# Seven block products instead of eight in the last stage's 2048-feature projections, with sets of 1024 tokens and a reordered start

## The chip, the cores and the metric

The kernel runs on one core of a Trainium2 chip. The metric is the device time of one execution in microseconds (us). The engines are TensorE (PE; its weight loads are listed as PEld), VectorE (DVE), ScalarE (ACT), GpSimd (POOL) and SyncE (SP), which only issues DMAs here. Each engine works through its own instructions in program order and waits on semaphores for the others.

## What is computed

Four layers follow one another on x, 32 sequences of 128 tokens with 512 features (4096 tokens in all):

```
x = layernorm(x) scaled, shifted by a condition                    # layer 0
u = up_w(rmsnorm(x)*scale); x = x + down_w(quantize(val*gelu(gate)))   # layer 1, FF = 2048
x = x + up(relu(down(x)))          # layer 2, matrices made per sequence
x = x + alpha_a * W_o(attention(ada_rmsnorm(x)))                   # layer 3, first half
u = ada_rmsnorm(x)                                                 # layer 3, second half
x = x + alpha_f * ((silu(u @ gate_w.T) * (u @ hidden_w.T)) @ out_w.T + out_b)
```

The last line is the one that the change rewrites: `gate_w` and `hidden_w` are 2048 x 512, `out_w` is 512 x 2048. All of it is float32 in and out. A float32 product is made of three matmuls of the 32-bit matmul type: each operand is split into a high part (a copy in the matmul type) and a low part (what is left), and high*high, high*low and low*high are added up in PSUM (`product3`, L133 to L137).

## The kernel before

The program has three parts, `phase_a` (layers 0 and 1), `phase_b` (layer 2 and attention) and `phase_c` (the feed-forward half of layer 3). Each part writes one function per engine; the order of the work on an engine is the order in which these functions issue it, and semaphores with fixed counts tie the engines together. There is no scheduler.

**phase_a** goes through the 32 sequences one by one, software pipelined: while sequence t is projected (L653 to L662, `up`, four blocks j of 24 matmuls), sequence t+1 is normalised and sequence t-1 is multiplied with the ternary `down` weights (L683 to L692). At the start SP issues the loads in a fixed order (L322 to L335: conditions, row weights, x of sequence 0, feature weights, four pieces `up_raw` of 2 MB of the up weights, two pieces of the down weights). The first sequence needs a row `shift` that is computed on the core, stored to DRAM by ACT (L452) and loaded back as a broadcast (L455 to L457); ACT splits the up weights (`weights_hi`, L385), DVE makes their low parts (`weights_lo`, L513). The mean of the absolute down weights is taken on DVE (`magnitude`, L486), then they are made ternary (`ternary`, L501).

**phase_b** does one sequence per round, and a round t works on sequences t+1, t, t-1 and t-2 at once. `LAST_ROUNDS` (L43) is 31: rounds 31, 32 and 33 are issued by `phase_c`, which puts its own first work between theirs (the `fill` arguments; L1483 to L1487 for ACT, L1556 to L1560 for DVE). POOL normalises the softmax there (L868) and adds the residual x3 (L893).

**phase_c** works in 8 groups of 512 tokens. The weights are stationary and the 512 tokens move. All 16 blocks j of 128 features of gate and hidden weights lie in SBUF, split, for the whole stage. For group t and block j (PE, L1578 to L1603):

- 12 matmuls into `b_gate` and 12 into `b_hid` (four pieces of 128 input features, three matmuls each);
- `down` for the block before (L1566): 12 matmuls into four banks `b_out`, with the 256 KB piece `d_raw` of `out_w` that SP has loaded (L1304), ACT has copied (`d_hi`, L1428) and POOL has subtracted (`d_lo`, L1384);
- ACT takes the silu out of `b_gate` (L1425), DVE multiplies with `b_hid` (`prod`, L1502), ACT copies (`s_hi`, L1433), DVE subtracts (`s_lo`, L1504).

At chosen blocks j, four per group, the next group's tokens are normalised, transposed on PE (L1601) and split. So each j alternates 24 matmuls of projection and 12 of `down` on PE.

## Time and profile before

| what | value |
|---|---|
| median of 3 runs | 2812.36 us (2810.52 to 2817.59) |
| the profiled execution's own time | 2810.86 us |
| its span, first to last instruction | 2809.0 us |
| mean granted TensorE clock | 0.982 of full speed |
| PE busy | 2702.0 us, 96% |
| DVE, ACT, POOL busy | 1228.1, 1027.9, 708.4 us |
| HBM read, written | 207.57 MB, 42.14 MB |

The span is from the first to the last instruction on the core; the execution's own time is 1.9 us longer. Busy time on PE is modelled and overlaps: a stream of matmuls is read better from how many start in a window than from how long one is said to last. The granted clock is the share of the full 2.4 GHz that PE was given; it has two levels here, 1.00 and 0.50.

### The profile page before, as it was taken

The page shows a single profiled execution, that of the slowest core. Times are in us where ns is not written, and L with a number is a line of the kernel's source. Part 1 is how long each engine was busy: PE and PEld are TensorE (multiplying, and loading weights), DVE is VectorE, ACT ScalarE, POOL GpSimd, SP SyncE. Part 2 cuts the span into 40 slices and gives each one's busy share as a digit, 9 for nine tenths or more (in the row PEclk, how much of TensorE's full clock was granted, in tenths as well). Part 3 has the DMA queues.
Part 4 walks back from the last instruction along what each step waited for, and adds up shares of the span by engine and source line. Part 5 has one row for each costly group of instructions (what it writes and reads, how often), then busy time and mean ns, then how long its engine had stood idle before and what let it go on. Part 6 is the DMA issues. An engine that isn't in the chain of part 4 may idle for free.

```text
span 2809.0 us, 36704 instructions
## 1 busy us (share of the span) xinstructions
PE 2702.0 (96%) x13296; PEld 2060.8 (73%) x13296; DVE 1228.1 (44%) x2035; ACT 1027.9 (37%) x1915; POOL 708.4 (25%) x698
## 2 busy tenths in 40 slices
...
GB/s 249 114 139 168 163 162 158 152 165 159 175 136 72 125 55 60 70 59 56 56 56 68 63 64 105 87 49 68 53 68 71 50 79 56 64 75 46 82 76 45
DMA packets 293235, 268.33 MB, mean 96 GB/s; under 512 B 210352, under 2 KB 210352, under 8 KB 291184
## 3 DMA queue, kind: packets, MB, share of 16 engines
...
q10 hardware_dynamic: 400, 0.72, 0.1%
...
HBM read 207.57 MB, written 42.14 MB: 89 GB/s over the span
## 4 chain that ended last, share of the span: by engine, by line
PE 83%; issue 6%; DVE 3%; POOL 3%; DMA 2%; ACT 2%; SPq 0%; POOLq 0%; ACTq 0%; DVEq 0%
PE bank L135 24%; PE bank L137 23%; PE bank L136 23%; PE bank L691 4%; PE bank L1104 3%; PE bank L679 2%; POOL b_prob L868 1%; PE bank L1142 1%; PE bank L1179 1%; DMA c_d_raw<-in_out_t 1%; PE bank L1164 1%; POOL b_x_bu L878 1%; PE bank L1601 1%; ACT b_prob_t L919 1%; DMA a_hq_t<-a_h_q 0%
## 5 line engine op out<-in xcount | busy, mean ns | idle before, releaser
L135 PE MATMUL bank<-a_up_hi,a_h_hi 128*128 128x512 f32 x1024 | 416.4, 407 | 8.6 <-DVE a_h_lo L541 3.7
L135 PE MATMUL bank<-c_u_hi,c_w_hi 128*128 128x512 f32 x1024 | 403.9, 394 | 0.0
L137 PE MATMUL bank<-a_up_hi,a_h_lo 128*128 128x512 f32 x1024 | 401.5, 392 | 0.0
L137 PE MATMUL bank<-c_u_hi,c_w_lo 128*128 128x512 f32 x1024 | 401.2, 392 | 0.0
L136 PE MATMUL bank<-c_u_lo,c_w_hi 128*128 128x512 f32 x1024 | 401.2, 392 | 0.0
L136 PE MATMUL bank<-a_up_lo,a_h_hi 128*128 128x512 f32 x1024 | 400.9, 392 | 0.0
L1502 DVE TENSOR_TENSOR c_prod<-bank,c_prod 128x512 f32<-128x512 f32 x128 | 88.5, 692 | 642.2 <-PE bank L137 642.2
L1384 POOL TENSOR_TENSOR c_d_lo<-c_d_raw,c_d_hi 128x512 fp32r<-128x512 f32 x128 | 164.5, 1286 | 780.3 <-ACT c_d_hi L1428 780.3
L523 DVE TENSOR_TENSOR a_hidden<-bank,a_hidden 128x512 f32<-128x512 f32 x128 | 88.5, 691 | 471.6 <-PE bank L137 471.6
L135 PEld LDWEIGHTS bank<-a_up_hi,a_h_hi 128*128 128x128 f32 x1024 | 193.6, 189 | 103.3 <-issue 53.7
L395 ACT ACTIVATE a_hidden<-bank 128x512 f32<-128x512 f32 x128 | 76.5, 598 | 438.5 <-PE bank L137 427.2
L1425 ACT ACTIVATE c_prod<-bank 128x512 f32<-128x512 f32 x128 | 76.5, 598 | 432.2 <-PE bank L137 431.2
L137 PEld LDWEIGHTS bank<-a_up_hi,a_h_lo 128*128 128x128 f32 x1024 | 193.6, 189 | 42.3
L137 PEld LDWEIGHTS bank<-c_u_hi,c_w_lo 128*128 128x128 f32 x1024 | 192.1, 188 | 43.8
L136 PEld LDWEIGHTS bank<-c_u_lo,c_w_hi 128*128 128x128 f32 x1024 | 192.3, 188 | 42.2
L135 PEld LDWEIGHTS bank<-c_u_hi,c_w_hi 128*128 128x128 f32 x1024 | 192.2, 188 | 42.1
L136 PEld LDWEIGHTS bank<-a_up_lo,a_h_hi 128*128 128x128 f32 x1024 | 193.7, 189 | 37.6
L136 PE MATMUL bank<-c_d_lo,c_s_hi 128*128 128x512 f32 x512 | 199.8, 390 | 0.0
L135 PE MATMUL bank<-c_d_hi,c_s_hi 128*128 128x512 f32 x512 | 199.6, 390 | 0.0
L137 PE MATMUL bank<-c_d_hi,c_s_lo 128*128 128x512 f32 x512 | 199.4, 389 | 0.0
L868 POOL TENSOR_TENSOR b_prob<-b_prob,b_inv 128x512 f32<-128x512 f32 x128 | 133.2, 1041 | 190.7 <-DVE b_inv L1042 190.6
L1433 ACT ACTIVATE c_s_hi<-c_prod 128x512 fp32r<-128x512 f32 x128 | 80.6, 630 | 242.2 <-DVE c_prod L1502 242.2
...
## 6 DMA issues: line engine op xcount, KB each, us to landing
a_ring<-in_gen_t SPq DMA_DIRECT2D x128, 512.0 KB, 4.5
c_d_raw<-in_out_t SPq DMA_DIRECT2D x128, 256.0 KB, 2.8
gen_dram<-a_stage SPq DMA_DIRECT2D x128, 128.0 KB, 5.0
a_x<-in_x SPq DMA_DIRECT2D x32, 256.0 KB, 4.3
a_raw_up_raw<-in_up_t SPq DMA_DIRECT2D x4, 2048.0 KB, 19.9
x_dram<-a_x SPq DMA_DIRECT2D x32, 256.0 KB, 3.1
...
```

The costliest lines, as they stand in the source:

```text
L135: nc.tensor.matmul(out, a[0], b[0], start=first, stop=False)
L136: nc.tensor.matmul(out, a[0], b[1], start=False, stop=False)
L137: return nc.tensor.matmul(out, a[1], b[0], start=False, stop=last)
L395: nc.scalar.activation(hidden[:, j * 512:(j + 1) * 512], gate_bank[j % 2][:, :], ACT.Gelu)\
L523: nc.vector.tensor_tensor(part, val_bank[j % 2][:, :], part, ALU.mult).then_inc(s["hid"], 1)
L691: done = nc.tensor.matmul(y_bank[:, :], hq_t[:, f, :], g.down_q[:, f, :], start=(f == 0), stop=(f == Q - 1))
L868: nc.gpsimd.tensor_tensor(prob[c % 2][:, :, :], prob[c % 2][:, :, :], inv[c % 2][:, :].unsqueeze(2).to_broadcast([P, HC, P]), ALU.mult)\
L1104: last = nc.tensor.transpose(dst[:, c * P:(c + 1) * P], src[:, c * P:(c + 1) * P], g.ident[:, :])
L1384: nc.gpsimd.tensor_tensor(d_lo[j % 2][:, :], d_raw[j % 2][:, :], d_hi[j % 2][:, :].bitcast(F32), ALU.subtract).then_inc(s["d_lo"], 1)
L1425: nc.scalar.activation(prod[:, :], b_gate[:, :], ACT.Silu).then_inc(s["silu"], 1)
L1433: nc.scalar.activation(s_hi[j % 2][:, :], prod[:, :], ACT.Copy).then_inc(s["s_hi"], 1)
L1502: nc.vector.tensor_tensor(prod[:, :], b_hid[:, :], prod[:, :], ALU.mult).then_inc(s["prod"], 1)
```

## The change

phase_c is written anew. The tokens go in 4 sets of 1024 (two halves of 512). For a block j the gate and hidden weights (2 x 128 features) by the two halves of the input features (2 x 256) form a 2 x 2 block matrix A, the input features by the token halves a 2 x 2 block matrix B. The product A*B is made with seven block products instead of eight (the scheme of Winograd and Strassen): sums of blocks are formed first, S1 to S4 of the weights and T1 to T4 of the tokens, and products are added up in PSUM and from PSUM copies. A block product is 6 matmuls (256 input features, three matmuls per 128). Beside it:

- The sums S of the weights are made by POOL in the first set (`combine_w`, four instructions of 128 x 256 per block), split by ACT and DVE (128 x 1792 each), stored to DRAM (2 x 0.9 MB per block) and loaded back in sets 1 to 3, two blocks in SBUF at a time.
- One set has 16 blocks j of projection with the `down` of the first token half between them (`down(k - 1)` for j > 0), and then 17 `down` in a row: the last of the first half and 16 of the second half, whose `s2` tiles were kept.
- `LAST_ROUNDS` is 29: five rounds of phase_b are issued by phase_c. The 8 sequences of set 0 are squared in rounds 29 and 30, transposed and adapted in round 31 (the new `extra` calls), summed and split in round 32; the first weights are split at the end of round 32 and, on DVE, after round 33.
- In phase_a, up weights 1 to 3 are loaded only when the first `shift` has landed; ACT splits piece 1 before the first square; DVE does the rows before the conditions and h_lo before the second weights_lo; `magnitude` moves from DVE to ACT; the mean and the ternary weights move behind `multiply(1, 1)`; the PE matmul that adds up the sums moves behind `up(1, 1)`. An unused identity in bf16 goes.

The core of the diff (line numbers of the changed kernel are used where the text speaks of it):

```diff
-LAST_ROUNDS = NT - 1
+LAST_ROUNDS = NT - 3
# phase_a, SP
-        for j in range(2):
-            sp.dma_start(up_raw[:, j, :, :, :], a["up_t"][j, :, :, :, :]).then_inc(g.landed[j], 16)
-        load_x(Tile(0, 1))
-        for j in range(2, J):
+        for j in range(J):
+            if j == 1:
+                load_x(Tile(0, 1))
+                sp.wait_ge(s_shift[0], 16)
             sp.dma_start(up_raw[:, j, :, :, :], a["up_t"][j, :, :, :, :]).then_inc(g.landed[j], 16)
# phase_a, ACT
+        def magnitude(k):
+            act.wait_ge(g.parts[k], 16)
+            nc.scalar.activation(g.down_q[...], down_raw[k % 2][...], ACT.Abs, accum_out=w_sum[:, k:k + 1])
...
+            if t.i in (0, 1):
+                magnitude(2 * t.i)
+            if t.i == 1:
+                magnitude(3)
...
+        weights_hi(1)
         run(body, -1)
# phase_a, DVE
-            if t.i == 1:
-                ternary(0)
             multiply(t, 0)
             if t.i == 0:
                 weights_lo(3)
+            multiply(t, 1)
             if t.i == 1:
+                mean()
+                dve.wait_ge(s_wq, 4)
+                dequantize(p)
+                ternary(0)
                 ternary(1)
# phase_c, POOL
+        def combine_w(j):
+            pool.wait_ge(s_raw, 48 * (j + 1))
+            for n, (to, x, y, op) in enumerate(((S1, A21, A22, ALU.add), (S2, S1, A11, ALU.subtract),
+                                                (S3, A11, A21, ALU.subtract), (S4, A12, S2, ALU.subtract))):
+                if n in (1, 3):
+                    pool.wait_ge(s["sw"], 4 * j + n)
+                nc.gpsimd.tensor_tensor(wf[:, to, :], wf[:, x, :], wf[:, y, :], op).then_inc(s["sw"], 1)
...
+                if j:
+                    second(u - 1)          # s2 = silu(gate, second half) * hidden
+                down_lo(k)
+                if e == 0 and j + 1 < Q:
+                    combine_w(j + 1)
...
+                if 5 <= j < 9:
+                    residual(2 * e, j - 5) # four instructions of 128 x 256
# phase_c, ACT, one block j of set e
+                if j:
+                    hidden_hi(k - 1)
+                copy(u, 0, p1s)
+                if more and 1 <= j <= 8:
+                    square(8 * (e + 1) + j - 1, junk[:, :])
+                if j:
+                    silu(u - 1, g2, "c12", "silu2")
+                copy(u, 1, u2s)
+                silu(u, g1, "c11", "silu1")
+                if more and 2 <= j <= 9:
+                    adapt(8 * (e + 1) + j - 2)
+                copy(u, 2, u3s)
+                if e == 0 and j + 1 < Q:
+                    weights_hi(j + 1)
+                if more and 1 <= j <= 8:
+                    normalize(8 * (e + 1) + j - 1)
+                down_hi(k + 1)
# phase_c, PE
+        def term(u, m, n, to, first):
+            for c in range(2):
+                pairs = ((w_hi, u_hi), (w_hi, u_lo), (w_lo, u_hi))
+                for i, (w, x) in enumerate(pairs):
+                    done = nc.tensor.matmul(to[:, :], w[u % 2][:, m, part], x[n][:, c, :], ...)
...
+                if u:
+                    pe.wait_ge(s["prod"], u)
+                term(u, A11, B11, b_x, True).then_inc(s["xz"], 1)      # T1
+                term(u, A12, B21, b_z, True).then_inc(s["xz"], 1)      # T2
+                if e + 1 < SETS and 2 <= j <= 9:
+                    transpose(8 * (e + 1) + j - 2)
+                pe.wait_ge(s["cp"], 3 * u + 1)
+                term(u, S2, T2, b_x, False).then_inc(s["xz"], 1)       # T3
+                term(u, S1, T1, b_y, True).then_inc(s["y"], 1)         # T4
+                pe.wait_ge(s["cp"], 3 * u + 2)
+                term(u, S3, T3, b_x, False).then_inc(s["xz"], 1)       # T5
+                if j:
+                    down(k - 1)
+                pe.wait_ge(s["cp"], 3 * u + 3)
+                term(u, A22, T4, b_x, False).then_inc(s["xz"], 1)      # T6
+                pe.wait_ge(s["c22"], u + 1)
+                term(u, S4, B22, b_y, False).then_inc(s["y"], 1)       # T7
+            for j in range(Q - 1, 2 * Q):
+                down(2 * Q * e + j)
```

In the text the seven products of one block are called T1 to T7 in the order in which PE issues them, as marked above; `b_x`, `b_y` and `b_z` are one PSUM bank each, and the next block uses the same three. `copy` n of ACT (L1531) takes `b_x` out to SBUF after T1, T3 and T5; DVE adds banks and copies (`add_gate1`, `add_hidden2`, `add_gate2`) and multiplies (`multiply`).

**DVE within a group, before.** The place is one block j in the middle of the stage (`c_prod` is gate times hidden, `c_y` an output tile, `c_u_lo` a low part of the next tokens):

```order
L1536 TENSOR_TENSOR c_u_lo_12313<-c_ada,c_u_hi_12312 128x4x128 [waits c_s_u_hi]
L1502 TENSOR_TENSOR c_prod<-bank,c_prod 128x512 [waits c_s_silu,c_s_hid]
L1504 TENSOR_TENSOR c_s_lo_12316<-c_prod,c_s_hi_12314 128x512 [waits c_s_s_hi]
L1529 TENSOR_TENSOR c_y_12338<-c_y_12338,c_alpha_12344 128x512 [waits c_s_yb,c_res0]
L1531 TENSOR_TENSOR c_y_12338<-c_y_12338,c_x_res_12342 128x512 [waits c_s_ya]
```

**DVE within set 0, now.** One block j (`c_g` are gate halves, `c_s_2` a kept tile, `c_w_lo` the low weights of the next block):

```order
L1649 TENSOR_TENSOR c_s_lo_11717<-c_g_11710,c_s_hi_11715 128x512 [waits c_s_s_hi]
L1657 TENSOR_TENSOR c_g_11710<-bank,c_p1s 128x512 [waits c_s_cp,c_s_s_lo,c_s_xz]
L1662 TENSOR_TENSOR c_s_2_11730<-bank,c_u3s 128x512 [waits c_s_cp,c_s_y]
L1643 TENSOR_TENSOR c_w_lo_11725<-c_wf,c_w_hi_11723 128x1792 [waits c_s_w_hi]
L1667 TENSOR_TENSOR c_g_11710<-bank,c_g_11710 128x512 [waits c_s_silu1,c_s_xz]
L1674 TENSOR_TENSOR c_g_11711<-bank,c_u2s 128x512 [waits c_s_s2,c_s_cp,c_s_y]
```

The weights' low part now stands directly ahead of the `multiply` (L1667) on which T1 of the next block waits; in sets 1 to 3 that row is absent.

**DVE at the end of the 16 blocks of a set, now** (the last block's `multiply`, then the first `down` of the row of 17; `c_al` are the output tiles):

```order
L1667 TENSOR_TENSOR c_g_11710<-bank,c_g_11710 128x512 [waits c_s_silu1,c_s_xz]
L1674 TENSOR_TENSOR c_g_11711<-bank,c_u2s 128x512 [waits c_s_s2,c_s_cp,c_s_y]
L1649 TENSOR_TENSOR c_s_lo_11717<-c_g_11710,c_s_hi_11715 128x512 [waits c_s_s_hi]
L1649 TENSOR_TENSOR c_s_lo_11716<-c_s_0_11728,c_s_hi_11714 128x512 [waits c_s_s_hi]
L1679 TENSOR_TENSOR c_al_11751<-bank,c_al_11751 128x512 [waits c_s_rb,c_s_out]
L1679 TENSOR_TENSOR c_al_11752<-bank,c_al_11752 128x512 [waits c_s_rb,c_s_out]
L1679 TENSOR_TENSOR c_al_11753<-bank,c_al_11753 128x512 [waits c_s_rb,c_s_out]
L1679 TENSOR_TENSOR c_al_11754<-bank,c_al_11754 128x512 [waits c_s_rb,c_s_out]
L1649 TENSOR_TENSOR c_s_lo_11717<-c_s_1_11729,c_s_hi_11715 128x512 [waits c_s_s_hi]
L1683 TENSOR_TENSOR c_al_11751<-c_al_11751,c_res_11718 128x512 [waits c_s_ya]
```

The low part that `down(15)` needs (third row) stands behind an addition that waits for T7 of the last block; before, nothing of that kind stood between two rows L1502 and L1504.

**ACT at the start of phase_a, before** (`a_up_hi` is a piece of the up weights, `a_x_n` the first sequence, normalised):

```order
L452 DMA row_dram<-a_early_row_out 32x3x512
L387 ACTIVATE a_up_hi<-a_raw_up_raw 128x4096
L456 DMA a_shift_72<-row_dram 128x512
L456 DMA a_shift_73<-row_dram 128x512
L420 ACTIVATE a_x_n,a_stats_76<-a_x_0_62 128x512
L387 ACTIVATE a_up_hi<-a_raw_up_raw 128x4096
L430 ACTIVATE a_x_n<-a_x_0_62,a_stats_76 128x512
L440 ACTIVATE a_h_hi_66<-bank,keep_cond_f 128x128 x4
```

**and now:**

```order
L464 DMA row_dram<-a_early_row_out 32x3x512
L388 ACTIVATE a_up_hi<-a_raw_up_raw 128x4096
L468 DMA a_shift_72<-row_dram 128x512
L468 DMA a_shift_73<-row_dram 128x512
L388 ACTIVATE a_up_hi<-a_raw_up_raw 128x4096
L426 ACTIVATE a_x_n,a_stats_76<-a_x_0_61 128x512
L434 ACTIVATE a_x_n<-a_x_0_61,a_stats_76 128x512
L448 ACTIVATE a_h_hi_66<-bank,keep_cond_f 128x128 x4
```

The second piece of the weights moved ahead of the first square.

## Rows read from the trace of the kernel before

**Rows 1.** The page: busy time, share of the span, instructions, of PE.
```profile
PE 2702.0 (96%) x13296; PEld 2060.8 (73%) x13296; DVE 1228.1 (44%) x2035; ACT 1027.9 (37%) x1915; POOL 708.4 (25%) x698
```

**Rows 2.** Windows: length, busy PE, PEld, DVE, ACT, POOL, then granted clock, DMA share, GB/s.
```profile
0.00:45.90 45.90, 12.46 (x46) 8.39 (x46) 9.89 (x12) 11.54 (x9) 7.01 (x18) 0.66 0.83 323
...
1692.00:1727.20 35.20, 22.70 (x115) 15.45 (x113) 16.36 (x28) 15.77 (x33) 8.07 (x7) 0.67 0.07 23
...
1727.20:2799.90 1072.70, 1071.76 (x4721) 874.40 (x4719) 280.44 (x384) 331.10 (x623) 219.37 (x193) 1.00 0.21 69
```

**Rows 3.** Waits of PE: waited for, us in total, times, longest.
```profile
PE bank L669 <- ACT a_x_n L430: 25.1, 1, 25.1
```

**Rows 4.** Timeline near the end: start, duration, engine, line, out<-in, idle before and releaser.
```profile
2786.12 0.39 PE L135 MATMUL bank<-c_d_hi,c_s_hi 128*128 128x512 f32 x1
...
2786.32 0.69 DVE L1502 TENSOR_TENSOR c_prod<-bank,c_prod 128x512 f32<-128x512 f32 x1 [4.75 <-PE bank L137]
...
2787.05 0.63 ACT L1433 ACTIVATE c_s_hi<-c_prod 128x512 fp32r<-128x512 f32 x1 [1.78 <-DVE c_prod L1502]
...
2787.71 0.69 DVE L1504 TENSOR_TENSOR c_s_lo<-c_prod,c_s_hi 128x512 fp32r<-128x512 f32 x1 [0.70 <-ACT c_s_hi L1433]
```

**Rows 5.** Groups of instructions: busy us, mean ns of one, idle before.
```profile
L1425 ACT ACTIVATE c_prod<-bank 128x512 f32<-128x512 f32 x128 | 76.5, 598 | 432.2 <-PE bank L137 431.2 <-DVE c_s_lo L1504 1.0
L1384 POOL TENSOR_TENSOR c_d_lo<-c_d_raw,c_d_hi 128x512 fp32r<-128x512 f32 x128 | 164.5, 1286 | 780.3 <-ACT c_d_hi L1428 780.3
L859 POOL TENSOR_TENSOR b_first_adapter<-b_first_adapter,b_late_base 128x1024 f32<-128x1024 f32 x16 | 38.6, 2415 | 54.6 <-DMA b_first_adapter<-gen_dram 54.5
L1494 DVE TENSOR_TENSOR c_w_lo<-c_raw_w_raw,c_w_hi 128x1024 fp32r<-128x1024 f32 x16 | 19.5, 1218 | 0.0
L1011 DVE TENSOR_TENSOR b_wt_lo<-b_raw_wt_raw,b_wt_hi 128x2048 fp32r<-128x2048 f32 x4 | 9.0, 2289 | 8.3 <-ACT b_wt_hi L906 8.3
L1415 ACT ACTIVATE c_w_hi<-c_raw_w_raw 128x1024 fp32r<-128x1024 f32 x16 | 16.7, 1049 | 1.2 <-DMA c_raw_w_raw<-in_ffn_w 1.2
L906 ACT ACTIVATE b_wt_hi<-b_raw_wt_raw 128x2048 fp32r<-128x2048 f32 x4 | 7.4, 1896 | 0.0
```

**Rows 6.** Timeline: a POOL and a DVE instruction that overlap.
```profile
2311.73 1.28 POOL L1384 TENSOR_TENSOR c_d_lo<-c_d_raw,c_d_hi 128x512 fp32r<-128x512 f32 x1 [6.19 <-ACT c_d_hi L1428]
...
2312.21 1.36 DVE L1504 TENSOR_TENSOR c_s_lo<-c_prod,c_s_hi 128x512 fp32r<-128x512 f32 x1 [1.45 <-ACT c_s_hi L1433]
```

**Rows 7.** Two stops of PE in the timeline, and windows at them (columns as rows 2).
```profile
72.19 0.55 PE L135 MATMUL bank<-a_up_hi,a_h_hi 128*128 128x512 f32 x1 [2.20 <-DVE a_up_lo L516]
...
72.20:75.60 3.40, 3.40 (x9) 2.70 (x10) 3.37 (x4) 0.00 (x0) 0.00 (x0) 0.54 0.00 0
...
1013.30 0.63 PE L1104 MATMUL bank<-keep_ident,b_first_x 128*128 128x128 f32 x4 [1.69 <-ACT b_ada L982]
...
1011.00:1014.00 3.00, 1.31 (x9) 1.07 (x10) 1.54 (x3) 2.69 (x7) 2.38 (x2) 1.00 0.00 0
```

**Rows 8.** Timeline of the start.
```profile
24.70 0.40 ACTq L452 DMA_DIRECT2D row_dram<-a_early_row_out  x1
...
39.68 1.26 POOL L374 TENSOR_TENSOR a_x<-a_x,a_shift 128x512 f32<-128x512 f32 x1 [13.21 <-DMA a_shift<-row_dram]
...
41.60 3.60 ACT L387 ACTIVATE a_up_hi<-a_raw_up_raw 128x4096 fp32r<-128x4096 f32 x1
...
49.58 1.12 DVE L541 SCALAR_TENSOR_TENSOR a_h_lo<-bank,keep_cond_f,a_h_hi 128x128 fp32r<-128x128 f32 x4
...
50.75 0.79 PE L135 MATMUL bank<-a_up_hi,a_h_hi 128*128 128x512 f32 x1 [3.71 <-DVE a_h_lo L541]
```

**Rows 9.** DMA: issues with KB and median us to landing (first 2 MB piece; out_w pieces); a window.
```profile
a_raw_up_raw<-in_up_t SPq DMA_DIRECT2D x1, 2048.0 KB, 13.6
...
c_d_raw<-in_out_t SPq DMA_DIRECT2D x128, 256.0 KB, 2.8
...
14.00:38.00 24.00, 6.87 (x35) 6.73 (x34) 8.54 (x10) 3.62 (x1) 2.74 (x3) 0.51 1.00 422
```

More of the change, by code:

```diff
@@ new lines, in phase_c @@
+    b_out = (bank[1], bank[5], bank[6], bank[7])
+    A11, A12, A22, S1, S2, S3, S4, A21 = range(8)
+    B11, B21, B22, T1, T2, T3, T4 = range(7)
+    order = (B11, T1, B21, T2, B22, T3, T4)
+    source = {B11: uf[0], B21: uf[2], B22: uf[3], T1: tm, T2: tm, T3: uf[1], T4: tm}
+    rounds = [Tile(0, t) for t in range(LAST_ROUNDS, NT + 2)]
+    s_in, in_left, s_raw = g.a_again, 16, sem("c_raw")
+    s_w, w_left, s_kept, kept_left = g.a_x, 16 * NT // 2, g.a_shift, 16 * NT // 2
+    s_down, s_outb = [sem("c_down0"), sem("c_down1")], sem("c_outb")
@@ new lines, in store @@
+        def store(h, q):
+            sp.wait_ge(s["yx"], 4 * h + q + 1)
+            sp.dma_start(out[h * 4 + q, :, :], al[q][:, :]).then_inc(s_stored[q], 16)
+        for n in range(2):
+            sp.wait_ge(last.stored[n], 16 * 4)
+        sp.wait_ge(last.s["adp"], 1)
+        for n in range(2):
+            load_x(n)
+        last.sync(rounds[0], lambda: [load_x(n) for n in range(2, 6)])
+        last.sync(rounds[1], lambda: [load_x(n) for n in range(6, 10)])
+        for n in range(10, 14):
+            load_x(n)
@@ L1328, in _ @@
+        sp.wait_ge(last.s["v_ps"], NT)
+        load_raw(0)
+        for n in range(14, 16):
+            load_x(n)
+        for t in rounds[2:]:
             last.sync(t)
         sp.wait_ge(last.s["x3"], NT)
-        sp.dma_start(d_raw[0][:, :], a["out_t"][0, :, :]).then_inc(s_down[0], 16)
-        for j in range(2, 5):
-            load_weights(j)
+        load_down(0)
+        load_raw(1)
+        keep_w(0)
+        sp.dma_start(out_b[:, :], a["rows"][4:5, :].to_broadcast([P, D])).then_inc(s_outb, 16)
@@ new lines, in _ @@
+        last.gpsimd(rounds[0], lambda: [rstd(i) for i in range(4)])
+        last.gpsimd(rounds[1], lambda: [rstd(i) for i in range(4, 8)])
+        last.gpsimd(rounds[2])
+        last.gpsimd(rounds[3], lambda: combine_w(0))
+        last.gpsimd(rounds[4])
+        for e in range(SETS):
+            for j in range(Q):
+                u, k = Q * e + j, 2 * Q * e + j
+                if j:
[3 more added lines that the diff above has]
+                    combine_w(j + 1)
+                if e + 1 < SETS and 1 <= j <= 8:
+                    rstd(8 * (e + 1) + j - 1)
+                if 5 <= j < 9:
+                    residual(2 * e, j - 5)
+            for j in range(Q):
+                down_lo(2 * Q * e + Q + j)
+                if j == 0:
+                    second(Q * e + Q - 1)
+                if 9 <= j < 13:
+                    residual(2 * e + 1, j - 9)
@@ new lines, in _ @@
+        last.vector(rounds[3], first_combos)
+        dve.wait_ge(last.s["score"], (NT - 1) * C)
+        last.vector(rounds[4])
+        weights_lo(0)
+        dve.wait_ge(last.s["x3"], NT)
+        for n in range(2):
+            dve.wait_ge(last.stored[n], 16 * NT // 2)
+        for e in range(SETS):
+            more = e + 1 < SETS
+            for j in range(Q):
+                u, k = Q * e + j, 2 * Q * e + j
+                if j:
+                    hidden_lo(k - 1)
+                if e and j == 0:
+                    for q in range(4):
+                        scale(2 * e - 1, q)
+                    for q in range(4):
+                        finish(2 * e - 1, q)
+                add_gate1(u)
+                add_hidden2(u)
+                if e == 0 and j + 1 < Q:
+                    weights_lo(j + 1)
+                multiply(u)
+                add_gate2(u)
+            hidden_lo(2 * Q * e + Q - 1)
+            hidden_lo(2 * Q * e + Q)
+            for j in range(Q):
+                k = 2 * Q * e + Q + j
+                if j:
+                    hidden_lo(k)
+                if j == 0:
+                    for q in range(4):
+                        scale(2 * e, q)
+                if j == 1:
+                    for q in range(4):
+                        finish(2 * e, q)
+                if more and 2 <= j < 13:
+                    combos(e + 1, j - 2)
```

785 lines of the change are left out of this document (405 added, 380 removed).

## The prediction, made before the changed kernel ran

> **What bounds it now.** I read the page first, then windows over the stages, PE's waits, and timelines where the change sets in. TensorE is busy for 96% of the span, VectorE for 44%, ScalarE 37%, GpSimd 25% [rows 1]: the time is what PE issues, plus its stops. The windows say where the stops are [rows 2]. In the feed-forward stage from 1727.2 us on, PE is busy for 1071.76 of 1072.7 us at full clock: it never waits, and each matmul there is paid for. 4608 of its 4721 instructions are matmuls of 512 columns (the rest transposes), so at 1072.7/4721 = 0.227 us per instruction and a little more for the long ones I take 0.23 us per matmul. The two other places that the change touches are not full: in the 35.2 us ahead of that stage PE is busy for 22.7 at a mean clock of 0.67, and in the first 45.9 us for 12.46 [rows 2], mostly in one wait of 25.1 us for the first normalised sequence [rows 3].
>
> So the change takes work away where PE is full, and puts PE in the way of other engines' hand-offs there. I take the sum part by part.
>
> **Matmuls removed.** Before, 8 groups x 16 blocks x 24 = 3072 projection matmuls; now 4 sets x 16 x 42 = 2688. 384 x 0.23 = -88.3 us. Set 0's transposes move into rounds of the stage before: 16 instructions of about 0.1 us go from here, -1.7. **-90.0.**
>
> **Hand-offs in the loop.** A product is 6 matmuls, 6 x 0.23 = 1.38 us, a `down` 12 x 0.23 = 2.76, a block 7 x 1.38 + 2.76 = 12.4. T3 waits for ACT's copy after T1, T5 for that after T3, T6 for that after T5. In the timeline DVE starts 0.20 us after the next matmul does, an ACT instruction starts 0.04 behind its DVE source, and DVE's additions last 0.69 [rows 4]; taking a bank out lasts 598 ns on ACT [rows 5]. A copy needs 0.20 + 0.60 = 0.8, under the 1.38 of T2 or T4 that lies in between; before T6 a `down` lies. The `multiply` that the next T1 waits for has T7 to hide in (1.38 against 0.20 + 0.69). No stop. The reloaded weights are 1.83 MB per block; at the 422 GB/s of a full stretch [rows 9] that is 4.3 us, plus 2.8 for a landing, 7 under 12.4. **0.**
>
> **Seams of the sets.** Where the cover is missing, the same durations stand open. The low part that `down(15)` needs now stands behind an addition that waits for T7: 0.2 + 0.69 + 0.04 + 0.69 = 1.7. `down(16)` waits for the first bank to be scaled: 1.0. `down(18)` stands behind four `finish` on DVE: 0.8. T6 of a set's first block has no `down` before it: its copy queues behind the silu, 0.9. That is 4.4 per set, four times: **+17.6.**
>
> **Set 0's weights.** Now one chain per block runs through POOL: silu2, `second` and `down_lo` (1.29 each), four sums of 128x256, the ACT split, DVE's low part, `multiply`, T1. No row shows 256 columns on POOL. From 1286 ns at 512 and 2415 at 1024 columns [rows 5] a straight line gives 1.286 - 0.565 = 0.72 each; the upper bound is no gain from the smaller size, 1.29. The 1792 columns lie between rows on ACT (1049 and 1896) and DVE (1218 and 2289) [rows 5]: 1.69 and 2.02. With T1 and its silu (1.38 + 0.2 + 1.2) and six hops of 0.04: 2.8 + 2.6 + 2.9 + 1.69 + 2.02 + 0.69 + 0.25 = 13.0, and 13.15 with one more wait, against PE's 12.4: 0.75 on each of ten blocks, 7.5. In blocks 5 to 8 POOL's residual (4 x 0.72 = 2.9) falls beside DVE's low part, and where a POOL and a DVE instruction overlap, the DVE one lasted 1.36 instead of 0.69 and ended 0.56 after POOL's: it stood still until POOL's was over [rows 6]. No row shows DVE against four POOL instructions in succession; I take it to stand for all of them, 4 x 2.9 = 11.6. **+19**; below, 0 (the sums run ahead of need), above, +51 (0.57 more for each of four sums in 14 blocks).
>
> The Trainium skill ("SBUF — State Buffer", "Who interferes with whom") calls the port pair that VectorE and GpSimd share an exclusive lock, held for one whole instruction. Rows 6 agree for one instruction; by the rule DVE would get in after the first of the four, the residual would cost 0.72 in place of 2.9 per block, and this term would be about 10 and the time 2779.
>
> **The row of 17 `down`.** Each step has 2.76 us, and a pair of `d_raw` pieces has 5.5: landing 2.8 [rows 9], ACT copy 0.63, POOL 1.29 make 4.7. That fits barely, and ahead of the pieces stand eight residual loads (2 MB, 4.9 us at 422 GB/s) and the next weights on SP's queue. I take two to three us per set, **+10** (0 if the queue is ahead; 30 if a piece is late as often as twice a set by the 4 to 5 us). Then POOL's `down_lo` overlaps DVE's `hidden_lo` in the steps as in rows 6: 0.1 x 17 x 4 less what hides, **+5** (up to 12).
>
> **Rounds 29 to 33.** They have PE gaps now (0.67 of the clock, 22.7 of 35.2 busy [rows 2]), and get more of ACT and DVE. Round 31: eight transposes and adapts in lockstep, one us beyond what is hidden each, +8. Round 32: 11 DVE sums and splits of 128x1024 at 1.22 (13.4 us) and 7 ACT copies at 1.05 [rows 5] in the gaps of the softmax chain; I charge +8. The end: the first weights' low part (2.02) behind the last output of round 33, and ACT queued behind a store, +5. Squares +2. **+23**; between +8 (gaps take most) and +40 (all of it on the path).
>
> **The start.** Now only 2 MB of up weights lie ahead of the row store, issued at 24.70, whose load held POOL's first addition until 39.68 [rows 8]; with the queues empty I expect it to land at about 25. But ACT now splits piece 1 ahead of the first square, and piece 1 is only requested then: 2 MB at 422 GB/s = 5.0, plus 2.5 to land, plus the 3.60 of the split [rows 8], plus the same work up to the first matmul: 41.5 instead of 50.75 [rows 8], -9. `magnitude` on ACT then stands before the next squares, and I give back 2. **-7** (-14 to +3).
>
> **At nothing:** the removed identity (nothing on PE's path), the last block's end (same outputs after the last matmul), `mean` and the ternary weights behind `multiply(1, 1)`: the sum matmul moves behind `up(1, 1)` with them; the 24 matmuls of that block hide 24 x 0.23 = 5.5 us of DVE's work, and without that cover PE would stop for up to as long.
>
> **Sum:** -90.0 + 17.6 + 19 + 10 + 5 + 23 - 7 = -22.4. Against the profiled execution's own 2810.86, which is 1.5 below the median of 2812.36, that is 2788.4; I say **2788**. A measurement of this kernel can tell 0.3%, 8.4 us, from no change: faster is below about 2804, slower above 2821.
>
> **Rivals.**
>
> *Hand-offs hidden.* The stops in seams, set 0 and transition are costed one by one as if nothing ran ahead. If PE's queue and the gaps of the rounds take two thirds of them, some +18 is left of the 67 (17.6 + 19 + 10 + 5 + 23 = 74.6, less 7): 2811 - 90 + 18 = **2739**. For it: PE never waits today though the same hand-offs exist [rows 2, 4]. Against it: the new waits stand directly in PE's order. Chance 0.22.
>
> *The clock falls at the new stops; ends slower.* A stop of 2.20 us at 72.19 was followed by 3.4 us in which 9 matmuls started at a clock of 0.54; at 0.23 it would be 14.8, so some 1.3 us were lost. A stop of 1.69 us at 1013.30 was followed by full clock [rows 7]. If blocks stop for longer than that once each, 64 x 1.3 = +85 comes on top: 2788 + 85 = **2873**. It decides from 22.4/1.3 = 17 falls on, which set 0 and two a set would give. For it: my stops in set 0's four residual blocks (2.9) are longer than 2.20. Against it: most of mine are 0.8 to 1.7. The Trainium skill ("TensorE: Matmul & The Clock Gate", "A second HAM failure mode: psum-queue depth-cycling") says that a kernel that cycled PSUM banks in each iteration idled briefly so often that the clock swung between its levels; that would be this rival, and the row at 1013.30 speaks against it so far. Chance 0.10.
>
> *POOL's chain dearer.* If 256 columns cost 1.29 on POOL, set 0 is +51 instead of +19: 2788 + 32 = **2820**, no change that can be measured. Rows 6 overlap speaks for it, the slope between 512 and 1024 columns against. Chance 0.13.
>
> **Numbers.** Forecast 0.55, with a range of its own of 2765 to 2808 (transition and tails from their lower to their upper bounds, not all at once). Below 2730 and above 2826 I leave out no more than 0.2: the clock rival and the extremes. Faster: forecast 0.55 less 0.04 above 2804, the first rival 0.22, and a little of the third, 0.75. Same: most of the third and that edge, 0.13. Slower: the clock and the third's upper end, 0.12.
>
> **What would show it.** In the profile after, the feed-forward stage has 384 matmuls less. Right: its clock stays at 1.00; four gaps per set near the last block and the first T6, of 0.8 to 1.7 us; in set 0 gaps at T1 with VectorE's `multiply` as releaser, about 2.9 in blocks 5 to 8; gaps at `down` released by POOL's `d_lo` in the rows of 17; the rounds 31 to 33 longer by some 20 us; a first up matmul near 41.5. Wrong: no gap at T1 in set 0 (POOL ran ahead), PEclk digits below 9 beyond 1727 us (clock rival), `combine_w` rows of 1.29 us (POOL rival), or a first up matmul later than 50.75, which would mean that piece 1 was the price of the early shift.

## The result: slower, 2847.5 us, and the profile after

The changed kernel takes 2847.5 us (median of four runs, 2846.45 to 2848.28) against 2811.4 us for the kernel before (four runs, 2810.22 to 2817.59); the ratio is 1.0124, 95% interval 1.0112 to 1.0136, so it is 1.2% slower. The forecast was 2788, with 2765 to 2808 around it and 2730 and 2826 as outer bounds: the result lies above them all, and a gain had been forecast. The profiled span is 2844.6 instead of 2809.0 us, 35.6 more.

The page of the changed kernel: busy time, the clock in 40 slices, and the chain that ended last.

```profile
PE 2661.7 (94%) x12881; PEld 2000.1 (70%) x12912; DVE 1364.8 (48%) x2147; ACT 1159.7 (41%) x2107; POOL 933.6 (33%) x945
...
PEclk7999999999999999999999997999999999999999
...
PE 74%; POOL 8%; issue 6%; DVE 4%; ACT 3%; DMA 3%; SPq 1%; POOLq 0%; DVEq 0%; ACTq 0%
PE bank L1759 18%; PE bank L136 15%; PE bank L138 14%; PE bank L137 14%; PE bank L696 4%; PE bank L1127 3%; PE bank L684 2%; POOL c_d_lo L1439 1%; POOL c_bias L1454 1%; POOL c_wf L1435 1%; PE bank L1165 1%; POOL c_res L1458 1%; DMA c_d_raw<-in_out_t 1%; PE bank L1205 1%; POOL b_prob L875 1%
```

PE is busy for 40 us less than before [rows 1], but the span grew: stops of PE ate it. Two names on the chain are new, `c_bias` and `c_res`, GpSimd's residual. Windows over the stages tell where (length, PE, PEld, DVE, ACT, POOL busy, granted clock, DMA share, GB/s): the hand-over, set 0's 16 blocks and its row of 17 `down`, the same of set 1, and of set 3.

```profile
1706.30:1748.30 42.00, 18.95 (x102) 12.12 (x102) 27.65 (x32) 15.47 (x22) 14.52 (x12) 0.71 0.06 19
1748.30:1969.70 221.40, 209.37 (x884) 164.78 (x884) 84.28 (x95) 112.64 (x186) 108.56 (x125) 0.98 0.61 220
1969.70:2035.00 65.30, 53.97 (x204) 40.40 (x205) 41.84 (x35) 25.02 (x40) 40.58 (x33) 0.92 0.45 145
2035.00:2238.90 203.90, 201.85 (x885) 163.11 (x883) 58.63 (x88) 86.52 (x169) 56.34 (x63) 1.00 0.49 181
2238.90:2304.30 65.40, 53.85 (x204) 40.52 (x205) 41.32 (x35) 25.03 (x40) 40.61 (x33) 0.92 0.43 144
...
2573.10:2773.60 200.50, 198.46 (x853) 159.92 (x851) 58.63 (x88) 65.60 (x113) 50.72 (x47) 1.00 0.46 167
2773.60:2835.50 61.90, 51.24 (x204) 38.41 (x204) 26.55 (x24) 17.73 (x32) 34.26 (x32) 0.97 0.35 107
```

In sets 1 to 3 a block of 54 matmuls without a transpose takes 12.555 us, 0.2325 per matmul, with no stop: the seven products work as planned. But 204 matmuls in a row of 17 `down` take 65.3, 65.4, 64.9 and 61.9 us, where 17 steps of 2.79 are 47.4. The waits of PE over the whole stage (waited for, us in total, times, longest) name who held it:

```profile
PE bank L136 <- DVE c_s_lo L1649: 25.3, 12, 4.9
PE bank L136 <- POOL c_d_lo L1439: 21.7, 12, 3.8
PE bank L1759 <- DVE c_g L1667: 8.1, 13, 2.4
PE bank L136 <- DVE c_al L1679: 3.5, 4, 0.9
PE bank L1759 <- DVE c_w_lo L1643: 2.9, 1, 2.9
PE bank L1759 <- ACT c_u3s L1531: 2.7, 4, 0.7
```

The first two rows, 47 us, all wait for the operands of a `down` (L136); 7.9 of them are the seams' stops of 1.38 and 0.59, once a set each. The terms of the prediction beside what this trace shows:

| term | forecast | measured | from |
|---|---|---|---|
| matmuls and transposes | -90.0 | -80.2 | 4224 x 0.2325 + 24 groups of transposes x 0.43, against 1072.6 |
| hand-offs in the loop | 0 | +1.3 | rest of the blocks' time |
| seams (1.38 + 0.88 + 0.59 + 0.69 per set) | +17.6 | +14.2 | stops of PE |
| set 0 | +19 | +17.5 | 221.4 - 203.9 |
| rows of 17 without their seams | +15 | **+61.9** | 257.5 - 68 x 2.79 - 5.9 |
| rounds 29 to 33 | +23 | +27.3 | last up matmul to first product: 788.8 against 761.5 |
| start | -7 | -6.3 | last up matmul at 959.5 instead of 965.8 |
| sum | -22.4 | +35.7 | span: +35.6 |

All but one are within 10 us of the forecast. The one is the row of 17.

### The profile page after: what moved, and what is told of

It is laid out like the page before. It is cut to its first block, busy times and chain, and to the rows that moved or that the text cites. A ratio compares the mean times of both kernels' runs of the same rounds, so it can differ in the third digit from the quotient of the medians.

```text
span 2844.6 us, 36391 instructions
## 1 busy us (share of the span) xinstructions
PE 2661.7 (94%) x12881; PEld 2000.1 (70%) x12912; DVE 1364.8 (48%) x2147; ACT 1159.7 (41%) x2107; POOL 933.6 (33%) x945
## 4 chain that ended last, share of the span: by engine, by line
PE 74%; POOL 8%; issue 6%; DVE 4%; ACT 3%; DMA 3%; SPq 1%; POOLq 0%; DVEq 0%; ACTq 0%
PE bank L1759 18%; PE bank L136 15%; PE bank L138 14%; PE bank L137 14%; PE bank L696 4%; PE bank L1127 3%; PE bank L684 2%; POOL c_d_lo L1439 1%; POOL c_bias L1454 1%; POOL c_wf L1435 1%; PE bank L1165 1%; POOL c_res L1458 1%; DMA c_d_raw<-in_out_t 1%; PE bank L1205 1%; POOL b_prob L875 1%
## 5 line engine op out<-in xcount | busy, mean ns | idle before, releaser
L136 PE MATMUL bank<-a_up_hi,a_h_hi 128*128 128x512 f32 x1024 | 416.9, 407 | 5.0 <-DVE a_up_lo L524 2.6
L1759 PE MATMUL bank<-c_u_hi,c_w_hi 128*128 128x512 f32 x896 | 358.4, 400 | 15.6 <-DVE c_g L1667 8.1
L1759 PE MATMUL bank<-c_u_lo,c_w_hi 128*128 128x512 f32 x896 | 354.5, 396 | 0.0
L1759 PE MATMUL bank<-c_u_hi,c_w_lo 128*128 128x512 f32 x896 | 354.5, 396 | 0.0
L136 PEld LDWEIGHTS bank<-a_up_hi,a_h_hi 128*128 128x128 f32 x1024 | 193.9, 189 | 99.5 <-issue 53.7
L136 PE MATMUL bank<-c_d_hi,c_s_hi 128*128 128x512 f32 x512 | 212.1, 414 | 50.6 <-DVE c_s_lo L1649 25.3
L1444 POOL TENSOR_TENSOR c_s<-c_s,c_g 128x512 f32<-128x512 f32 x64 | 83.0, 1297 | 529.0 <-ACT c_g L1535 529.0
L1759 PEld LDWEIGHTS bank<-c_u_hi,c_w_hi 128*128 128x128 f32 x896 | 169.2, 189 | 62.1 <-DVE c_w_lo L1643 10.3
L366 POOL TENSOR_TENSOR a_stats<-a_stats,keep_small 128x1 f32<-128x1 f32 x32 | 10.5, 327 | 575.9 <-DVE a_stats L578 575.8
L1759 PEld LDWEIGHTS bank<-c_u_hi,c_w_lo 128*128 128x128 f32 x896 | 169.3, 189 | 39.8
L1759 PEld LDWEIGHTS bank<-c_u_lo,c_w_hi 128*128 128x128 f32 x896 | 169.6, 189 | 37.7
L1541 ACT ACTIVATE c_d_hi<-c_d_raw 128x512 fp32r<-128x512 f32 x128 | 80.7, 630 | 263.5 <-PE bank L138 221.0
```

Of the source, the lines that this page charges most:

```text
L136: nc.tensor.matmul(out, a[0], b[0], start=first, stop=False)
L1444: nc.gpsimd.tensor_tensor(s2[u % Q][:, :], s2[u % Q][:, :], g2[:, :], ALU.mult).then_inc(s["s2"], 1)
L1541: nc.scalar.activation(d_hi[k % 2][:, :], d_raw[k % 2][:, :], ACT.Copy).then_inc(s["d_hi"], 1)
L1759: done = nc.tensor.matmul(to[:, :], w[u % 2][:, m, part], x[n][:, c, :], start=first and c + i == 0, stop=c == 1 and i == 2, skip_group_ch ...
```

## Reading the row of 17

The steps of set 0's row (one `down` each, first to seventeenth), start to start, are 3.94, 2.87, 3.54, 2.89, 2.87, 2.89, 2.87, 3.14, **7.14, 5.26**, 3.02, **6.84, 4.98, 4.46**, 2.86, 2.86 and 2.88 us; sets 1 and 2 have the same pattern, and set 3 has 7.82 and 4.25, then three of 4.45 to 4.46. Two places, then. At the first (step 9), SP's queue in the timeline shows the loads of the residual, the first of eight and the last, and behind them the `out_w` pieces; ACT's copy of the first of those comes next:

```profile
1988.47 0.43 SPq L1351 DMA_DIRECT2D c_res<-x_dram  x1
...
1991.79 0.71 SPq L1352 DMA_DIRECT2D c_al<-row_dram  x1
1992.54 35.34 SPq L1345 DMA_DIRECT2D c_d_raw<-in_out_t  x9
...
1999.28 0.63 ACT L1541 ACTIVATE c_d_hi<-c_d_raw 128x512 fp32r<-128x512 f32 x1 [5.08 <-DMA c_d_raw<-in_out_t]
...
2001.86 0.79 PE L136 MATMUL bank<-c_d_hi,c_s_hi 128*128 128x512 f32 x1 [4.08 <-DVE c_s_lo L1649]
```

The piece asked for at 1992.54 reached ACT 6.7 us later, where the median was 2.8 [rows 9], and PE stood for 4.08 us. At the second place (steps 11 to 14) POOL has no idle time at all:

```profile
2004.04 2.85 POOL L1454 TENSOR_TENSOR c_bias<-c_al,c_out_b 128x256 f32<-128x256 f32 x2
2006.86 1.43 POOL L1458 TENSOR_TENSOR c_res<-c_res,c_bias 128x256 f32<-128x256 f32 x2
2008.24 1.29 POOL L1439 TENSOR_TENSOR c_d_lo<-c_d_raw,c_d_hi 128x512 fp32r<-128x512 f32 x1
2009.49 2.87 POOL L1454 TENSOR_TENSOR c_bias<-c_al,c_out_b 128x256 f32<-128x256 f32 x2
2012.33 2.84 POOL L1458 TENSOR_TENSOR c_res<-c_res,c_bias 128x256 f32<-128x256 f32 x2
2015.13 1.71 POOL L1439 TENSOR_TENSOR c_d_lo<-c_d_raw,c_d_hi 128x512 fp32r<-128x512 f32 x1
...
2016.99 0.48 PE L136 MATMUL bank<-c_d_hi,c_s_hi 128*128 128x512 f32 x1 [3.77 <-POOL c_d_lo L1439]
```

Between two `d_lo` stand four residual instructions: 2 x 0.72 + 2 x 0.72 = 2.9 us alone, and twice that where DVE's sums and splits for the next tokens ("sums" below) run beside them (2.85 for two instead of 1.43). With `d_lo`'s 1.29 that is 4.2 to 7 us for a step that PE does in 2.8. The clock falls behind both stops, as windows around them show (columns as above):

```profile
1998.00:2006.00 8.00, 4.14 (x10) 3.27 (x11) 5.54 (x4) 3.14 (x5) 5.30 (x4) 0.64 0.28 93
2006.00:2013.00 7.00, 6.91 (x28) 5.10 (x26) 4.74 (x5) 4.21 (x6) 7.00 (x7) 0.92 0.16 47
2013.00:2022.00 9.00, 4.83 (x14) 3.39 (x13) 4.92 (x3) 1.48 (x3) 9.00 (x9) 0.81 0.11 29
```

So the theory had two causes in the row, POOL's residual and the loads ahead of the pieces, with half clock behind each; the rival was that the row's own double buffers, or DVE's sums, hold it whatever POOL and SP do.

## Experiments

The kernel before ran again beside every experiment, with a median of 2813.3 to 2815.3 us there (2811.4 above); each ratio is to that. Since its own time moves by some 4 us between the experiments, what an edit of a few us did is read from the trace.

**1. The residual small.** GpSimd's instructions stay, on 8 columns, in the second half of each set; the rest of that part of the output is left out.

```diff
-                part = slice(i * D // 2, (i + 1) * D // 2)
+                part = slice(i * D // 2, i * D // 2 + (8 if h % 2 else D // 2))
...
```

> The changed kernel, with GpSimd's residual (alpha times the output bias, added to x3) of each set's second token half made on 8 columns of each 256 instead of all; that part of the output is left out. In the row of 17 downs the steps last 2.87 us where nothing stops TensorE; in the changed kernel the steps 9 to 14 last 7.14, 5.26, 3.02, 6.84, 4.98, 4.46. Theory (GpSimd's residual of 4 instructions stands between its down_lo, 4.2 us and more per step of 2.87): steps 11 to 14 come back to 2.9, step 9 stays, about 8 us per set, 31 us in all, near 2816. Rival (VectorE's sums for the next tokens and the out_w pieces' two buffers hold the row): the steps stay above 4, the time within 8 us of 2847.

Measured: 2825.8 us, ratio to before 1.0042 (1.0019 to 1.0064). Steps 9 to 14 of set 0: 7.21, 5.29, 2.94, 3.29, 4.27, 2.87; the four rows 235.2 instead of 257.5 us. Steps 11 to 14 came down, 9 and 10 stayed, as the theory said, with 22 us instead of 31. What is left is in sets 0 to 2; in set 3, which has no sums for next tokens, the steps are 2.87, 2.88, 2.87, 2.90. The POOL timeline tells why:

```profile
2018.30 1.79 POOL L1454 TENSOR_TENSOR c_bias<-c_al,c_out_b 128x8 f32<-128x8 f32 x2
2020.06 1.79 POOL L1458 TENSOR_TENSOR c_res<-c_res,c_bias 128x8 f32<-128x8 f32 x2
2021.81 1.26 POOL L1439 TENSOR_TENSOR c_d_lo<-c_d_raw,c_d_hi 128x512 fp32r<-128x512 f32 x1
2023.04 0.35 POOL L1454 TENSOR_TENSOR c_bias<-c_al,c_out_b 128x8 f32<-128x8 f32 x2
...
2018.81 1.22 DVE L1632 TENSOR_TENSOR c_u_lo<-c_uf,c_u_hi 128x1024 fp32r<-128x1024 f32 x1
2019.96 0.69 DVE L1649 TENSOR_TENSOR c_s_lo<-c_s,c_s_hi 128x512 fp32r<-128x512 f32 x1
2020.57 1.22 DVE L1632 TENSOR_TENSOR c_u_lo<-c_tm,c_u_hi 128x1024 fp32r<-128x1024 f32 x1
```

Two instructions of 8 columns last 0.35 us alone and 1.79 beside DVE's: each waits for one of DVE's. The first pair ends at 2020.09 and the second at 2021.85, 0.06 us after DVE's instructions of 1.22 us end (2020.03 and 2021.79).

**2. The loads spread.** Two per step at four steps instead of eight at one.

```diff
-                if j == 6:
-                    load_res(2 * e + 1)
+                if 6 <= j < 10:
+                    load_res(2 * e + 1, [j - 6])
...
```

> The changed kernel, with the eight residual loads of the second token half issued two at a time at four steps instead of eight at one, on SyncE's queue. Theory (the ninth step's 7.14 us is the out_w piece that stands behind 2 MB of residual loads, and the slow step after it the clock that fell at that stop): step 9 below 3.5 us and step 10 below 3.5, about 6 us per set, 25 in all, near 2823; if the residual then only starts earlier or later, the steps 12 to 14 stay. Rival (the piece is late for another reason, its two buffers): step 9 stays near 7, the time within 6 us of 2847.

Measured: 2829.0 us, ratio 1.0055 (1.0035 to 1.0074). Steps 9 and 10 are 2.90 and 2.86: the stop and the half clock behind it are gone in every set, as the theory said. But steps 11 to 14 became 6.41, 5.42, 5.43 and 4.45, so the rows fell by 17 us (to 240.3) and not by 25: in the changed kernel the first of the four residuals had fallen into the time that the late piece cost anyway (2004.04 above, right behind its stop). The waits of PE changed hands:

```profile
PE bank L136 <- POOL c_d_lo L1439: 27.4, 14, 3.8
...
PE bank L136 <- DVE c_s_lo L1649: 8.4, 9, 1.4
```

In set 3, without DVE's sums, steps 11 to 14 are 4.37, 4.46, 4.45 and 4.46: the residual's four instructions plus `d_lo`, 4.2 us by their own prices.

**3. Both edits.**

> Both edits together: small residual of the second halves (the rest of it left out) and residual loads spread. Theory (two separate causes, and half clock only behind their stops): all steps after the third at 2.9 to 3.1 us, no stop over 1.5 us, the granted clock 1.00 through the rows of 17, some 55 us less, near 2791. Rival (one cause hides another that is as long, or the clock falls at the seams' stops of 1.4 and 0.9 as well): no more than the larger of the two alone, 2810 or above.

Measured: 2799.4 us, ratio 0.9941 (0.9922 to 0.9961): faster than before. The rows are 53.2, 52.9, 52.9 and 50.8, 47.7 us less in all, where some 55 had been expected: no stop in them is over 1.4 us, but in sets 0 to 2 the steps 11 to 13 still last 3.3 to 4.3 us, since the instructions of 8 columns wait for DVE's as in run 1; in set 3 they last 2.9. The two edits together save more than the 22.3 and 17.2 us that each saves alone. Over set 0's row the clock is full:

```profile
1971.60:2025.00 53.40, 48.62 (x200) 36.23 (x199) 39.89 (x37) 26.08 (x41) 30.70 (x33) 1.00 0.52 171
```

The stops of 1.38 and 0.88 us are still in that window, so these do not cost clock. Two causes, and in the row half clock only behind their stops: the theory stands, the rivals (the row's own buffers, or DVE's sums by themselves) fall.

**4. The seams alone.** Both low parts ahead of the last addition on DVE (and both high parts ahead of the silu on ACT), and each bank's scaling released by its own matmuls.

```diff
-                add_gate2(u)
+                if j < Q - 1:
+                    add_gate2(u)
             hidden_lo(2 * Q * e + Q - 1)
             hidden_lo(2 * Q * e + Q)
+            add_gate2(Q * e + Q - 1)
...
-            dve.wait_ge(s["out"], Q * (h + 1))
+            dve.wait_ge(s["out"], 4 * Q * (h + 1) - 3 + q)
```

> The changed kernel with another order at each set's end alone: both low parts ahead of the last addition on VectorE, both high parts ahead of the silu on ScalarE, and each output bank's scaling released by its own three matmuls instead of by the whole down. Theory (the seams' stops are VectorE's order): the first stop 1.38 becomes 0.83, the second, 0.88, goes, the third (behind the four finishes, 0.59) stays: 1.4 us per set, 6 in all, near 2841. Rival (stops are shifted, the same work is done before the same down): rows of 17 stay at 65.3.

Measured: 2843.3 us, ratio 1.0100 (1.0080 to 1.0121). The first stop went from 1.38 to 0.80, the second is gone, but the third grew from 0.59 to 1.04: PE is there 1.0 us earlier in the row, and DVE's low part, behind the four `finish`, only 0.5. Blocks and rows together lost 4.4 us, 6 had been expected; the time, of two runs, can't be told from the changed kernel's.

**5. Set 0's sums first.** GpSimd makes the next block's sums ahead of `second` and `down_lo`.

```diff
+                if e == 0 and j + 1 < Q and j:
+                    combine_w(j + 1)
                 if j:
                     second(u - 1)
                 down_lo(k)
-                if e == 0 and j + 1 < Q:
+                if e == 0 and j == 0:
                     combine_w(j + 1)
```

> The changed kernel, with GpSimd's four sums for the next block's weights ahead of its second and down_lo in each block of set 0 instead of behind them. Theory (GpSimd's order is in the chain to the next block's T1): the blocks of set 0 from the third on fall from 12.99 to about 12.55 us, those of blocks 5 to 8 from 13.85 to 13.0 or less, the second one by some 2.5; set 0 loses 7 to 11 of its 21 us over set 3, near 2838. Rival (the ACT copy of the weights behind the third copy out of a bank sets it, whenever the sums are ready): blocks stay at 12.99, the time within 3 us of 2847.

Measured: 2841.9 us, ratio 1.0102 (1.0070 to 1.0133), two runs, by time alone not told from the changed kernel; the trace shows the effect. Blocks of set 0 take 212.6 instead of 221.4 us; the last ones 12.53 instead of 12.98, those with the residual 13.0 to 13.2 instead of 13.85. So the chain through POOL was half of the 17.5 us that set 0 lost, and its prices were as worked out: four sums in 3.06 us, 0.77 each (0.72 had been taken), the split 1.70 and 2.02. What the forecast had wrong is DVE beside the residual; the POOL and the DVE timeline of one such block in the changed kernel:

```profile
1855.92 3.08 POOL L1435 TENSOR_TENSOR c_wf<-c_wf 128x256 f32<-128x256 f32 x4
...
1859.75 1.45 POOL L1454 TENSOR_TENSOR c_bias<-c_al,c_out_b 128x256 f32<-128x256 f32 x2
1861.14 2.52 POOL L1458 TENSOR_TENSOR c_res<-c_res,c_bias 128x256 f32<-128x256 f32 x1
...
1860.77 2.30 DVE L1643 TENSOR_TENSOR c_w_lo<-c_wf,c_w_hi 128x1792 fp32r<-128x1792 f32 x1 [1.76 <-ACT c_w_hi L1526]
```

DVE lost 2.30 - 2.02 = 0.28 us, not 2.9: it did not wait for all four. The one that waited was POOL's, 2.52 us for one of 0.72.

**6. The start alone.** The kernel before, with the changed `phase_a`.

> The kernel before with the changed first part alone (order of the loads, ScalarE's second weight piece first, magnitude on ScalarE, the later mean). Theory (the start is a gain of its own, 6.3 us by the last up matmul at 959.5 instead of 965.8): 6 us less than before, a ratio near 0.998. Rival (what the start gains is lost at the hand-over to the next part, where TensorE stops 12 us for the last sequence anyway): within 1 us of before.

Measured: 2806.7 us, ratio 0.9970 (0.9959 to 0.9980), 8 us less. The start's gain carries through to the end; the rival falls.

**7. A whole version.** The output bias is added by DVE out of the bank, GpSimd's residual is gone in all halves; loads and stores one tile per step, finishing one tile per step, the sums of the next tokens three steps later, with the edits 4 and 5.

```diff
-            nc.vector.tensor_tensor(al[q][:, :], b_out[q][:, :], al[q][:, :], ALU.mult).then_inc(s["ya"], 1)
+            nc.vector.tensor_tensor(tmp[q][:, :], b_out[q][:, :], out_b[:, :], ALU.add).then_inc(s["ya"], 1)
...
+            nc.vector.tensor_tensor(tmp[q][:, :], tmp[q][:, :], al[q][:, :], ALU.mult).then_inc(s["rb"], 1)
...
-            nc.vector.tensor_tensor(al[q][:, :], al[q][:, :], res[q][:, :], ALU.add).then_inc(s["yx"], 1)
+            nc.vector.tensor_tensor(al[q][:, :], tmp[q][:, :], res[q][:, :], ALU.add).then_inc(s["yx"], 1)
...
-                if 9 <= j < 13:
-                    residual(2 * e + 1, j - 9)
```

> A whole version: the output bias is added by VectorE out of the bank (one more instruction of 0.69 us per output tile), GpSimd's residual is gone, residual loads and stores go one tile per step, the finishing one tile per step at four steps, sums of the next tokens three steps later, the four sums of the weights first on GpSimd, and the order at a set's end of the run on the seams. Theory (the row of 17 lost its time to GpSimd's residual, to the loads ahead of the out_w pieces, and to the seams; nothing else stands behind them): rows of 17 near 50.5 us (47.4 at 2.79 a step, 0.8 for the first seam, 1 to 2 for VectorE's sums beside down_lo) instead of 65.3, blocks of set 0 near 212, the whole some 66 less than the changed kernel, near 2782 to 2786, 1% below the kernel before. Rival (the added VectorE work meets its sums and GpSimd's down_lo at the same port in the row): steps of 3.3 to 4.4 where sums and down_lo meet, rows near 56, near 2805, not told from before.

Measured: 2777.4 us, ratio 0.9866 (0.9850 to 0.9883), faster than both. Set 0's blocks and its row, as windows:

```profile
1748.10:1956.70 208.60, 204.15 (x885) 163.92 (x885) 83.32 (x95) 112.31 (x185) 90.37 (x109) 0.99 0.66 233
1956.70:2008.30 51.60, 49.93 (x205) 37.33 (x206) 45.15 (x43) 25.22 (x39) 23.20 (x17) 1.00 0.58 184
```

The rows are 51.6, 50.0, 50.2 and 49.7. DVE is busy for 45 of 51.6 us there, more than in the changed kernel, and yet PE's waits for its `s_lo` over the stage fell from 25.3 to 6.0 us and none is left for POOL's `d_lo`: GpSimd keeps only its 16 `d_lo` and `second` in the row. The rival (rows near 56) falls.

**8. The hand-over and the first block.** Beside edit 7, three of set 0's eleven token sums and splits go from round 32 into round 33 and after; ACT's third copy stands ahead of the silu in a set's first block, and its first `d_hi` behind the copies.

```diff
-            for n in ((0, 1, 2), (3, 4, 5, 6), (7, 8, 9, 10), ())[i]:
+            for n in ((0, 1, 2), (3, 4, 5), (6, 7), ())[i]:
...
+                if e == 0 and j == 0:
+                    down_hi(k)
                 if e == 0 and j + 1 < Q:
                     weights_hi(j + 1)
```

> The whole version with bias on VectorE and, beside it: three of the eleven token sums and splits of set 0 on VectorE moved from round 32 into round 33 and one place later; in the first block of each set ScalarE's third copy ahead of the silu, and in the very first block ScalarE's d_hi behind the copies. Theory (round 32 is longer because softmax steps queue behind those sums; T6 of a first block waits for a copy behind the silu; the first copy waits behind d_hi for out_w): round 32 from 29.0 us to 25 to 26, the T6 stop of 0.69 gone in all four sets, the first stop of 1.5 us gone, 7 to 9 us less in all, near 2769. Rival (round 32 is bound by the products' chain itself, and the moved sums come ahead of the last output instead): the rounds together unchanged, only the 4 us of the first blocks, near 2773.

Measured: 2783.2 us, ratio 0.9896 (0.9879 to 0.9912): 0.3% slower than 7, though the two intervals just overlap. Set 0's blocks took 215.1 us instead of 208.6. Round 32 fell to 24.55 us as expected, round 33 rose from 12.5 to 14.7: 2 us net. The T6 stop stayed at 0.69, so it is the bare copy and not the silu. And a new stop came, at the second block's T1; POOL's timeline shows it (the first row is PE's):

```profile
1765.52 0.76 PE L1753 MATMUL bank<-c_u_hi,c_w_hi 128*128 128x512 f32 x1 [8.23 <-DVE c_g L1653]
...
1756.75 1.27 POOL L1436 TENSOR_TENSOR c_d_lo<-c_d_raw,c_d_hi 128x512 fp32r<-128x512 f32 x1 [10.97 <-ACT c_d_hi L1522]
1757.98 3.00 POOL L1432 TENSOR_TENSOR c_wf<-c_wf 128x256 f32<-128x256 f32 x4
```

The `d_hi` that nobody needed soon had moved back: its `d_lo` started 11.9 us after the set's first matmul instead of 5.6 in run 7, and the sums of the next weights, in haste, queue behind it on POOL.

**9. The sums ahead of that `d_lo`.** As 8, with `combine_w(1)` ahead of `down_lo(0)`, `d_hi` behind the weights' copy, and the third copy back in its place.

> The whole version with bias on VectorE and the three token sums in round 33 (as in the run before), but in the very first block GpSimd makes the four sums of the next weights ahead of its first down_lo, ScalarE's first d_hi stands behind the copy of those weights, and the three copies stand as in the changed kernel. Theory (the 8.2 us stop of the run before came from down_lo, held by the late d_hi, standing ahead of the sums on GpSimd): no stop over 3 us after the first block, the first block at 13 to 14 us instead of 20.6 and 15.5, blocks of set 0 near 206, rounds 32 and 33 together 39.3 as in the run before, near 2771. Rival (the stop was the late landing of the next raw weights): a stop of 5 us or more stays at the second block's T1, near 2780.

Measured: 2774.7 us, ratio 0.9858 (0.9836 to 0.9880). The 8.2 us stop is gone, 2.39 stays there; the first block takes 15.3 us and set 0's blocks 208.3, where 13 to 14 and 206 had been expected. What stays is the rival's, POOL now waits for the landing of the raw weights:

```profile
1754.66 3.06 POOL L1432 TENSOR_TENSOR c_wf<-c_wf 128x256 f32<-128x256 f32 x4 [6.83 <-DMA c_wf<-in_ffn_w]
```

The theory of the 8.2 us stop holds, its gain was overrated; the time can't be told from that of 7.

## Why the prediction was wrong, step by step

- **What bounds it, hand-offs in the loop**: right. Sets 1 to 3 show full clock and no stop in the loop.
- **Matmuls removed**: right in kind, 9.8 us short. 384 fewer at 0.23 each is what left, but the matmuls of a `down` start every 0.2325 us now and every 0.227 before, with the same shapes; 1536 of them give 8 us back. Why is open.
- **Seams**: right, 3.54 per set for 4.4.
- **Set 0**: the sum, 17.5 for 19, is near by luck; the mechanism is right in part. Against set 1, the first three blocks lost 10.6 us (the start of the set, stops of up to 2.4 us and half clock), for which there was no term. The blocks behind them lost 6.9: 0.4 to 0.6 in most of them by the chain through POOL, where 0.75 was forecast, and 0.9 in blocks 5 to 8, where 2.9 was forecast. The rule that was weighed there (the Trainium skill, "SBUF — State Buffer", "Who interferes with whom") holds for this trace: DVE gets in between GpSimd's instructions, and lost 0.28 us (the lines under 5) and not 2.9. It would have made the term 10 instead of 19.
- **The row of 17 `down`**, the step that failed: +61.9 for +15. It priced the loads at "two to three us per set", +10, with 30 as upper bound. Run 1 against run 3 shows 25.4 us (235.2 - 209.8), some 6.4 per set: the stop of 4 us or more, and 1.4 to 2.4 behind it at half clock. And it left out POOL's residual of the second half, which stands in the row at four steps: the prediction counted the residual only where it meets set 0's weights. Its own prices give 4 x 0.72 + 1.29 = 4.2 against 2.76 per step, 23 us for the four sets; run 2 against run 3 shows 30.5 (240.3 - 209.8), with DVE's sums beside it and the clock. The two overlap: the first residual hides in the time of the late piece, so that without both the rows are 47.7 shorter and not 55.9. What run 3 leaves, 14 us above 68 x 2.79 and the seams, is near the forecast's 15 by luck: some 7 are what the instructions of 8 columns still cost, and 6 come from steps that last 2.88 us without a stop.
- **Rounds 29 to 33**: right. By DVE's last multiply of each round, round 31 took 35.0 instead of 23.9 and round 32 29.0 instead of 21.8; run 8 shows that DVE's sums are part of round 32.
- **The start**: right in size (run 6: 8 us). The first up matmul came at 38.98 us instead of 41.5, and 5.5 us, not 2, were given back behind it.
- **The clock rival**: its place was half right. Stops of 3.8 and 4.1 us were followed by a granted clock of 0.81 and 0.64; those of 1.4 and 0.9 were not. It cost 1.4 to 2.4 us behind each load stop, and was never its own cause.
- **The rival of hidden hand-offs** fell. Its sum was off too: a third of 67.6 is 22.5 and not 18, which makes 2743.
